# A fused image, text, memory and expert kernel: when the second half of the gather rows is formed, where the last query product stands, and how the weight update signals

### What is the reference?

```python
# per image: 1024 grid points, 8 sampled points each, bilinear from a 128x128x64 map
q_feat = bilinear_sample(feature_map, ref)
off = (gelu(layer_norm(q_feat @ W_o1 + b_o1)) @ W_o2 + b_o2) * OFFSET_SCALE
sampled = bilinear_sample(feature_map, ref + off * scale)     # a gather per point
h = attention(q_feat @ W_q.T, sampled @ W_k.T, sampled @ W_v.T)
h = concat([h, text_tokens], axis=1)                          # 8 images and a text slot
# memory: one gradient step over all tokens, and only then the queries
x = layernorm(h)
keys, queries, values = x @ Wk, x @ Wq, x @ Wv
gWs, gbs = grad(loss)(Ws, bs)          # two layers: x = x + silu(x @ Ws[i] + bs[i])
nWs = Ws * (1 - LR * WD) - LR * gWs / (sqrt(gWs * gWs) + EPS)   # nbs alike
h = h + _lmm(nWs, nbs, queries)
# experts: router, the best 2 of 6, three layers each
h = h + ffn(layernorm(h))
```

### Which lines change?

The copy of the bilinear weights into PSUM, the second half of the row numbers and the step of the row base move from the last round of a turn (for the next image) to the head of the turn that uses them, with a `sync`; the setup ahead of the loop loses the same for the first image. After the loop, the last image's query product `q` moves from before `gradients` to behind the product `hq`, the ScalarE copies of the two change places, and the waits for these copies move to the instructions that reuse the banks. In the update the bias sums get a bank and a signal of their own, `gsum` is given after the weight sums alone, one `keep_busy` matmul goes, and the `ratio` of the biases moves behind the placing of the first layer's new weights.

```diff
--- before.py
+++ after.py
@@ -401,8 +401,6 @@
             pe.wait_ge(sem("dz1_done"), LAST_SLOT)
             pe.wait_ge(read("lr"), LAST_SLOT)
             transpose4(b_v[1], T["dz1"]).then_inc(made("dz1t"), 1)
-            pe.wait_ge(read("v"), LAST_SLOT)
-            mm(v, par("mq"), T["uT"]).then_inc(made("q"), 1)
             pe.wait_ge(read("k1t"), LAST_SLOT)
             gradients(LAST_SLOT, AUX_B, lambda name: PRIME + SLOTS + 1, lambda name: LAST_SLOT)
 
@@ -426,10 +424,10 @@
             moved("k0", b_w)
             moved("dz2t", b_aux[2])
             moved("k1t", b_aux[1])
+            act.wait_ge(made("hq"), LAST_SLOT)
+            copy(h_all[:, IMAGES, :], b_w[:, :]).then_inc(read("hq"), 1)
             act.wait_ge(made("q"), LAST_SLOT)
             copy(q_all[:, IMAGES, :], b_v[0][:, :]).then_inc(read("q"), 1)
-            act.wait_ge(made("hq"), LAST_SLOT)
-            copy(h_all[:, IMAGES, :], b_w[:, :]).then_inc(read("hq"), 1)
 
         def last_slot_vector(dve, step, sync, link):
             full = MAX_ALR / C
@@ -479,13 +477,14 @@
             pe.wait_ge(sem("grad_whole"), 1)
             for b in range(2):
                 layers = grad[:, 0:256].rearrange("p (l b j) -> p l b j", l=2, b=2)[:, :, b, :]
-                pe.matmul(b_aux[1][:, 0:128].rearrange("p (l j) -> p l j", l=2), par("stacks")[:, b * 128:(b + 1) * 128],
+                last = pe.matmul(b_aux[1][:, 0:128].rearrange("p (l j) -> p l j", l=2), par("stacks")[:, b * 128:(b + 1) * 128],
                           layers, start=(b == 0), stop=(b == 1))
+                if b == 1:
+                    last.then_inc(made("gsum"), 1)
             for b in range(2):
-                last = pe.matmul(b_aux[1][:, 128:130], par("stacks")[:, b * 128:(b + 1) * 128], grad[:, 256:258],
+                last = pe.matmul(b_v[1][:, 128:130], par("stacks")[:, b * 128:(b + 1) * 128], grad[:, 256:258],
                                  start=(b == 0), stop=(b == 1), skip_group_check=True)
-            last.then_inc(made("gsum"), 1)
-            keep_busy(1)
+            last.then_inc(sem("gsum_bias"), 1)
             pe.wait_ge(sem("ghat_done"), 1)
             pe.matmul(b_aux[2][:, 0:C], par("mkrep", C), gtmp[0:C, 0:C], start=True, stop=True
                       ).then_inc(made("gw1"), 1)
@@ -496,8 +495,7 @@
                 last = pe.matmul(b_w[:, cols], h_all[:, SLOTS, cols], ident, start=False, stop=(j == PAIRS - 1),
                                  skip_group_check=True)
             last.then_inc(made("hq"), 1)
-            pe.wait_ge(read("q"), LAST_SLOT)
-            pe.wait_ge(read("hq"), LAST_SLOT)
+            pe.matmul(b_v[0][:, :], par("mq"), T["uT"][:, :], start=True, stop=True).then_inc(made("q"), 1)
             pe.wait_ge(updated, 1)
 
             half = [slice(0, C), slice(C, P)]
@@ -512,6 +510,10 @@
                 at = CAUX.index((name, s))
                 wait_read(last_in(place[(name, s)], CAUX[:at]))
                 dst = cbank[(name, s)]
+                if place[(name, s)] == 5 and last_in(5, CAUX[:at]) is None:
+                    pe.wait_ge(read("q"), LAST_SLOT)
+                if place[(name, s)] == 2 and last_in(2, CAUX[:at]) is None:
+                    pe.wait_ge(sem("gsum_bias_read"), 1)
                 if name == "z1":
                     last = pe.matmul(dst[:, 0:width(s)], nw[:, 0, :], q_of(s), start=True, stop=True)
                 elif name == "z2":
@@ -578,6 +580,7 @@
                 at = base_of(s)
                 if first:
                     after(pe, y_done, s - 1)
+                    pe.wait_ge(read("hq"), LAST_SLOT)
                 pe.wait_ge(cread("r3"), s + 1)
                 pe.matmul(y_bank[s % 2][:, 0:width(s)], par("eb3")[at:at + ROUT, :], routT(s), start=first, stop=False,
                           skip_group_check=True).then_inc(sem("eb3_made"), 1)
@@ -719,13 +722,16 @@
 
             dve.wait_ge(made("gsum"), 1)
             dve.tensor_copy(gtmp[0:C, 0:C], b_aux[1][0:C, C:2 * C]).then_inc(sem("ghat_done"), 1)
-            link(dve.tensor_copy(grad2[:, 0:130], b_aux[1][:, 0:130]))
-            ratio(bs, gb)
+            step(dve.tensor_copy(grad2[:, 0:C], b_aux[1][:, 0:C]))
+            dve.wait_ge(sem("gsum_bias"), 1)
+            dve.tensor_copy(gb, b_v[1][:, 128:130]).then_inc(sem("gsum_bias_read"), 1)
             dve.wait_ge(made("gw1"), 1)
             link(dve.tensor_copy(g1, b_aux[2][:, 0:C]))
             ratio(w1, g1)
             move(w1, g1)
             place_blocks(0, w1, updated)
+            dve.wait_ge(sem("gsum_bias_read"), 1)
+            ratio(bs, gb)
             move(bs, gb)
             dve.tensor_scalar(hnb[:, :], npar[:, bs], 0.5, None, ALU.mult).then_inc(updated_bias, 1)
             ratio(w2, g2)
@@ -1524,12 +1530,7 @@
                 points_round(r, first, None)
             sync()
             rows_live(0, None)
-            rows_live(1, None)
             points_round("shares", first, None)
-            dve.wait_ge(rows_b, PRIME + 1)
-            link(dve.tensor_scalar(row_base[:, :], row_base[:, :], float(H * W), None, ALU.add))
-            step(dve.tensor_copy(wts[:, :, :].rearrange("p n k -> p (n k)"),
-                                 wts_next[:, :, :, :].rearrange("p n a b -> p (n a b)")))
             for tile in (qry, h_all[:, 1, :]):
                 step(dve.memset(tile[:, :], 0.0))
             step(dve.memset(prob[:, :, :, :], 1.0))
@@ -1583,6 +1584,14 @@
                                           bc(wts[:, c, j * 8:j * 8 + 8].rearrange("p (n k) -> p n k", k=4), C), ALU.mult
                                           ).then_inc(weighed, 1)
 
+                dve.wait_ge(issued_b, i + PRIME)
+                rows_live(1, now)
+                dve.wait_ge(weighed, i * (PAIRS * CHUNKS) + 2 * PRIME)
+                step(dve.tensor_copy(wts[:, :, :].rearrange("p n k -> p (n k)"),
+                                     wts_next[:, :, :, :].rearrange("p n a b -> p (n a b)")))
+                dve.wait_ge(rows_b, i + (PRIME + 1))
+                step(dve.tensor_scalar(row_base[:, :], row_base[:, :], float(H * W), None, ALU.add))
+                sync()
                 for r in range(CHUNKS):
                     weigh(r)
                     if r == 3:
@@ -1606,12 +1615,6 @@
                         sync()
                         rows_live(0, now)
                     if r == 7:
-                        step(dve.tensor_copy(wts[:, :, :].rearrange("p n k -> p (n k)"),
-                                             wts_next[:, :, :, :].rearrange("p n a b -> p (n a b)")))
-                        dve.wait_ge(issued_b, i + (PRIME + 1))
-                        rows_live(1, now)
-                        dve.wait_ge(rows_b, i + (PRIME + 2))
-                        step(dve.tensor_scalar(row_base[:, :], row_base[:, :], float(H * W), None, ALU.add))
                         mlp_round(r, now, slot(i))
                 sync()
             dve.sem_clear(s_dve)
```

### Where does the old version spend its time?

One profiled execution on the slowest core, in us unless ns is written; L12 is line 12 of the kernel. 1 busy time (PEld: TensorE's weight loads), 2 busy tenths in 40 slices (PEclk: granted clock), 3 DMA queues, 4 the chain that ended last, 5 costly groups with the idle time before them and its releaser, 6 DMA issues.

```text
span 866.7 us, 12755 instructions
## 1 busy us (share of the span) xinstructions
PE 653.9 (75%) x3871; PEld 465.7 (54%) x3871; DVE 692.1 (80%) x1717; ACT 318.1 (37%) x824; POOL 496.6 (57%) x526
## 2 busy tenths in 40 slices
PE   5486767687776767776776677677668888999997
PEld 4374566466655655654575556556556654433321
DVE  6697988797888788887977897889779779978644
ACT  1143225223321431242224134222332337776774
POOL 4677777777777777777777777777775000000000
PEclk9588988989699997999989799899997999999999
DMA  6243343334333433343343334333332000235665
GB/s 223 86 158 104 104 153 107 103 105 155 103 103 103 151 105 105 111 144 106 106 151 105 106 103 153 106 105 103 105 106 86 1 1 0 56 95 131 166 166 144
DMA packets 32863, 95.86 MB, mean 111 GB/s; under 512 B 9788, under 2 KB 10776, under 8 KB 31560
## 3 DMA queue, kind: packets, MB, share of 16 engines
q0 software_dynamic: 24896, 67.35, 26.0%
q1 hardware_dynamic: 7728, 28.01, 11.1%
q10 hardware_dynamic: 216, 0.22, 0.1%
HBM read 93.03 MB, written 2.51 MB: 110 GB/s over the span
## 4 chain that ended last, share of the span: by engine, by line
POOL 54%; issue 19%; PE 17%; DVE 7%; DMA 1%; POOLq 1%; ACT 0%; SPq 0%; DVEq 0%
POOL gath L894 54%; PE b_kv L561 3%; PE b_v L573 3%; PE b_aux L602 2%; PE b_w L602 1%; PE b_smp L573 1%; DMA xref<-x_ref 1%; PE b_kv L371 1%; PE b_aux L582 1%; PE b_aux L527 1%; PE b_aux L549 1%; DVE gathw L1581 1%; PE b_aux L537 0%; PE b_aux L520 0%; DVE ho L1477 0%
## 5 line engine op out<-in xcount | busy, mean ns | idle before, releaser
L894 POOL DMA_INDIRECT gath<-x_pairs,row x512 | 486.7, 951 | 163.4 <-issue 155.7
L1581 DVE TENSOR_TENSOR gathw<-gath,b_w 128x512 f32<-128x512 f32 x256 | 158.5, 680 | 97.2 <-DMA gath<-x_pairs,row 96.7
L1083 PE MATMUL b_smp<-w_early,gathw 128*128 128x128 f32 x1024 | 165.3, 315 | 81.2 <-DVE gathw L1581 81.2
L1083 PEld LDWEIGHTS b_smp<-w_early,gathw 128*128 128x128 f32 x1024 | 133.1, 160 | 126.3 <-DVE gathw L1581 118.2
L1094 PE MATMUL b_kv<-w_late,smpT 128*128 128x128 f32 x512 | 118.3, 318 | 101.7 <-DVE h_all L1483 97.6
L1094 PEld LDWEIGHTS b_kv<-w_late,smpT 128*128 128x128 f32 x512 | 90.5, 221 | 119.4 <-issue 104.3
L1134 ACT ACTIVATE smpT<-b_smp 128x512 f32<-128x512 f32 x64 | 38.2, 597 | 180.6 <-PE b_smp L1083 180.4
L1477 DVE TENSOR_REDUCE ho<-av 128x64 f32<-128x512 f32 x66 | 63.9, 968 | 0.0
L1095 PE MATMUL b_v<-w_late,smpT 128*128 128x128 f32 x256 | 60.3, 325 | 0.0
L1269 ACT ACTIVATE prob<-score 128x64 f32<-128x64 f32 x64 | 16.4, 256 | 106.9 <-DVE score L1488 106.9
L1095 PE MATMUL b_kv<-w_late,smpT 128*128 128x128 f32 x256 | 53.5, 293 | 0.0
(11 more groups left out here) (420 smaller groups left out, 1210.7 us busy)
## 6 DMA issues: line engine op xcount, KB each, us to landing
gathw<-rout_out SPq DMA_DIRECT2D x48, 256.0 KB, 4.9
xref<-x_ref SPq DMA_DIRECT2D x9, 1024.0 KB, 5.4
gath<-x_pairs,row POOLq DMA_INDIRECT x512, 2.7
tokens_out<-h_all SPq DMA_DIRECT2D x8, 256.0 KB, 2.0
w_late<-late SPq DMA_DIRECT2D x1, 2025.5 KB, 11.0
gathw<-rout_out SPq DMA_DIRECT2D x6, 192.0 KB, 4.3
w_early<-early SPq DMA_DIRECT2D x1, 424.0 KB, 3.5
rout_out<-xref ACTq DMA_DIRECT2D x8, 24.0 KB
```

Source lines behind the costliest of these rows:

```text
L894: pool.indirect_dma_start(dst, None, table, bass.IndirectOffsetOnAxis(ap=index.bitcast(U32), axis=0), engine_sem=index_used).then_inc(done ...
L1083: last = pe.matmul(b_smp[:, j * 128:(j + 1) * 128], gathw[:, c % 2, k, j * 128:(j + 1) * 128], ident, is_transpose=True, start=(k == 0), s ...
L1581: dve.tensor_tensor(gathw[:, c % 2, :, j * 128:(j + 1) * 128].rearrange("p k (n c) -> p n k c", n=2), gath[:, c % RING, two, :].rearrange( ...
```

### What were the times without the change?

| what | value |
|---|---|
| median of 3 runs | 872.96 us (869.72 to 874.61) |
| the profiled execution | 868.65 us, span 866.7 us |
| busy share | TensorE matmul 75%, VectorE 80%, ScalarE 37%, GpSimd 57% |
| GpSimd gathers (L894) | 512 of 951 ns, 486.7 us busy, 163.4 us idle before them, 155.7 of it "issue" |
| chain that ended last | POOL 54%, issue 19%, PE 17%, DVE 7% |

### What happened to the run time?

The kernel needs nearly the same time, 0.44% more.

The changed kernel takes 874.17 us (median of 12 runs, 871.65 to 879.61) against 870.83 us for the kernel before (12 runs, 867.46 to 874.61): a ratio of 1.0044, 95% interval 1.0027 to 1.0060. It is slower by some 3.8 us (2.3 to 5.2). The ratios here are estimates over all runs of the two kernels with an interval of their own, so they differ a little from the quotients of the medians (1.0038 here). The time lies inside the range that was forecast, but the kernel moved the other way than the sum of -0.6 us said. The profiled execution took 872.13 us with a span of 870.3 us, 3.6 us more than before.

The account below looks back on a forecast made before the run. GpSimd was taken to set the loop's pace, with TensorE's order exposed behind it and VectorE fully busy until the first query layer. Terms: -0.1 - 0.7 - 0.4 + 0.6 = -0.6 us of 873; forecast 872.2 us, range 869.3 to 874.6.

Parts of the forecast that it names:

- the sum of -0.6 us: Whole kernel: -0.1 for the last turn, -0.7 query product, -0.4 weight sums, +0.6 bias ratios; under 0.1% of 873 us.
- the one about the loop: Image loop: GpSimd sets the pace, waits for VectorE once, so moving the block (some 0.7 us a turn) changes nothing.
- The last turn: Loop's end: the block is gone, but the next scores await TensorE's key and value products; 0.0 to 0.1 us gained.
- 0.7 us gained by the query product behind the gradients: Behind the loop: the 1.02 us query product no longer stands before the gradient products on TensorE; 0.7 us gained.
- 0.4 by the earlier signal of the weight sums: Update: weight sums signal without the four small bias products; 0.51 us at most, about 0.4 us gained in effect.
- 0.6 lost by the bias ratios: Update: three bias ratio steps now stand after the product they ran beside; about 0.6 us comes back on VectorE.
- The rival named: Start of query layers: without the filler matmul the clock falls, some 6 us at half clock, 878 us; slower by over 0.5%: 0.06.

### Why was the prediction wrong?

**The step that failed** was the one about the loop: that GpSimd sets the pace there, waits for VectorE only once, and so the move of the block (the copy of the weights, the second half of the rows and the step of the base) to the head of the turn changes nothing. Pace and waits were read rightly; after the change, too, GpSimd waited for VectorE once, 7.7 us. But VectorE reaches GpSimd in a second way, without a semaphore. With the block gone from its old place, the two operations behind it, the sum `t_dp` + `dk` and the product `t_dp` x `t_d`, run about 0.7 us earlier against GpSimd's gathers. Before, the sum, with one operand in PSUM, was in flight when the eighth of the 64 gathers of a turn started; now the product is, with both operands in SBUF, and the gather takes 1.34 us instead of 0.95. GpSimd never catches up, since it runs from one gather to the next with 0.30 us between them. This is the main cause of the slower kernel: the 512 gathers take 489.0 us against 486.7, and the last one starts 2.2 us later.

**What shows it.** With the block alone moved, the kernel took 873.87 us, 1.0039 of the time before; with all but that move, 870.88 us, 1.0010 (0.9990 to 1.0030). With the sum and the product moved ahead of the block inside the last round, and nothing moved across the edge of the loop, the eighth gather was stretched as well and the time 873.87 us, 1.0026. With rows and base put off to the end of the first round it stayed stretched, at 873.81 us, 1.0028. With everything of the change in place, but the product's one operand left in PSUM, no eighth gather was stretched, the gathers took 486.6 us and the time was 870.44 us, 0.9999 (0.9976 to 1.0023) of before, below the whole interval of the changed kernel (1.0027 to 1.0060); the same edit in the kernel before gave 870.85 us, 0.9991 (0.9972 to 1.0010), so it has no gain of its own of this size. With the operand in PSUM the block also falls one gather later. That this is not what cured it is shown by a count over the traces of all eight kernels: the eighth gather took 1.29 to 1.36 us all 24 times that the product with both operands in SBUF was in flight at its start, and 0.94 to 0.95 us the other 40 times, among them six with the copy in flight and seven with the product reading one operand from PSUM.

The Trainium skill, in "SBUF — State Buffer", section on the two separate sides of SBUF, says that VectorE and GpSimd share a pair of ports under an exclusive lock, and that an operation of VectorE with two SBUF inputs holds it against a GpSimd operation that reads SBUF: whichever starts first keeps it and the other blocks. The traces agree where a gather starts 0.07 us behind such an operation: it took 1.43 us. Behind one by 0.01 us the gather took 0.95 us and VectorE's operation 0.73 instead of 0.69, though VectorE's had started first. They do not show the lock held for the whole gather: in the kernel before, the product that starts 0.51 us into the eighth gather takes its usual 0.69 us.

**The last turn.** Forecast was a gain of 0.0 to 0.1 us from the missing block, because the next scores wait for TensorE's products. That was right; VectorE now waits 1.81 us for them in the trace. Of that, 1.1 us is the granted clock, which fell to 0.79 on average over 676 to 684 us. It fell there as well in the kernel with the block back at its old place, and not in the one with the block alone moved, so the move alone does not bring it.

**The update.** Forecast: 0.7 us gained by the query product behind the gradients, 0.4 by the earlier signal of the weight sums, 0.6 lost by the bias ratios, with the last turn -0.6 in sum. (From the 872.96 us known then, this sum gives 872.4 us, not the 872.2 us stated.) The traces show 0.7 gained by the gradient sum and 0.35 by the copy that awaits the signal, as forecast. Another 0.3 us, which was not in the sum, is gained at the copy of the first layer's gradient behind it. Its product now starts 0.27 us behind the copy that awaits the signal instead of 0.43, with the filler matmul no longer in between; and the three bias ratio steps, taken as hidden before the change, had held the copy until 708.79 us, some 0.2 us after its product had ended. Where these steps stand now they cost 0.6 us. The net gain is about 0.75 us, so the mechanism and nearly the size were right. The time of the kernel with all but the move of the block cannot show so little.

**The rival named**, a fall of the clock at the start of the query layers for want of the filler matmul, did not come as a further one. From 714 to 745 us the granted clock is 0.94 in both kernels; each has one stretch of some 3.4 us at 0.50 there, before from 731.7 us and after from 739.0 us.

**What stays open.** 2.2 us more in the gathers less 0.75 us in the update make about 1.4 us. The measured loss is 2.3 to 5.2 us. The rest of this one trace lies at the falls of TensorE's clock, 1.1 us at the exit of the loop and 1.1 us behind 735 us, but these falls differ from run to run: from the end of the last gather to the end of the span it is 200.3 us before, 201.8 after, and between 199.3 and 205.5 in the six other kernels, in no order that follows the change. Whether later gathers make such falls likelier was not settled. How many gathers are stretched is also known from one execution of each kernel only: with all but the move of the block the gathers took 488.1 us, two of the eighth ones stretched, and with rows and base put off 488.3 us, though the times are 1.0010 and 1.0028.

### What carries over to other kernels?

An engine that waits for no semaphore can still be held up: compare the mean duration of the pacing engine's instructions (951 against 955 ns here), and then find the few that grew. Where GpSimd issues indirect gathers back to back, look at which VectorE operation is in flight when each starts; one operand in PSUM, or a shift of a few tenths of a us, decides over some 0.4 us per turn here. Before work is moved out of a stream that runs in step with such an engine, ask what moves up into its place.

### What did the runs show of the hardware that was not expected?

Over the eight traces 193 of 4,096 gathers are longer than 0.995 us, and every one of them has a VectorE operation with two SBUF operands in flight at its start. The stretch is the rest of that operation less about 0.12 us: with an end 0.20 us into the gather it is 0.08 us, with 0.52 us 0.40, with 0.65 us 0.53. An operation with one PSUM operand over the same start (`t_dp` + `dk`, to 0.48 us into the gather) costs nothing.

The hold is a matter of the start alone. Two-operand operations that start between 0.05 and 0.95 us into a gather keep their usual length to within 0.01 us. One that starts some 0.03 us or less before the gather loses instead: `t_res` + `t_s` on 128x512 then ends 0.72 us into the gather, up to 0.07 us longer than its usual 0.69 us, and the gather keeps its 0.95 us.

There is also a hold-up of VectorE near a gather's end. A short VectorE operation with one SBUF operand (L1384 before, 0.23 us alone) that starts 0.64 to 0.72 us into a gather takes 0.27 to 0.35 us and ends at about 0.99 us into it, wherever in that stretch it started; the gathers keep their 0.95 us.
